# Gating each adjacency load on the landing of an earlier one

## The edit

From the seventh load on, SyncE also waits, before it issues a load, until an earlier load has landed: the one two places ahead for a pair, the one three places ahead for a single piece. The wait for the ring slots stays. The first six loads, the item loads, and the work of the other engines are as before.

```diff
+def loads_ahead(load):
+
+    return (2 if len(LOADS[load]) == 2 else 3) if load >= 6 else 0
+
+
@@ load_pieces
                 if pieces_before(pieces[-1], A_UNITS):
                     sp.wait_ge(low_done, pieces_before(pieces[-1], A_UNITS))
+                ahead = loads_ahead(load)
+                if ahead:
+                    sp.wait_ge(a_in[(load - ahead) % A_UNITS], ((load - ahead) // A_UNITS + 1) * 16)
                 source = adj_blocks[BLOCK_AT[load]:BLOCK_AT[load + 1]].rearrange("(p c) -> p c", p=P)[:, 0:cols]
                 at = raw_at(pieces[0])
                 sp.dma_start(a_ring[:, at:at + cols], source).then_inc(a_in[load % A_UNITS], 16)
```

## What the kernel has to compute

```python
h = jnp.maximum(_layernorm(x, axis=-1), 0.0)          # x: 10000 x 128
items = item_feat @ W_item.T + b_item                 # 10000 x 128
b = h @ W_user.T + b_user
x = x + relu(adj @ items + b)                         # adj: 10000 x 10000, fp32
```

## Where the time went without the edit

| what | value |
|---|---|
| time, median of 3 runs | 183.85 us (182.95 to 183.95) |
| the profiled execution's own time | 183.32 us |
| its span, slowest core (core 0) | 181.6 us; the cores lie at 179.4 to 181.6 us |
| TensorE busy (matmuls) | 171.6 us, 95% |
| VectorE busy | 141.0 us, 78% |
| ScalarE busy | 115.6 us, 64% |
| DMA queue of the loads, share of 16 engines | 93.5% |
| moved | 56.95 MB, mean 314 GB/s |
| chain that ended last | DMA 54%, TensorE 13%, VectorE 11%, ScalarE 10% |

### One profiled run, no edit

The page is one execution under the profiler, slowest core; times in us unless marked ns, Lnnn a source line. Parts: engine busy times, 40 slices in busy tenths (PEclk is TensorE's granted clock), DMA queues, the critical chain, the costliest instruction groups (busy, mean ns, idle before and its releaser), DMA issues.

```text
span 181.6 us, 2411 instructions; the slowest of 8 cores (179.4 to 181.6 us)
## 1 busy us (share of the span) xinstructions
PE 171.6 (95%) x896; PEld 142.0 (78%) x896; DVE 141.0 (78%) x138; ACT 115.6 (64%) x117; POOL 0.2 (0%) x4
## 2 busy tenths in 40 slices
PE   6767999999999999999999999999999999999993
PEld 4556888687777788888888888887878888888663
DVE  2079199677799959959797897796877979888693
ACT  3055479956998965736765565566766756857560
POOL 0000000000000000000000000000000000000000
DMA  4999999999999999999999999999999999999622
GB/s 125 263 304 339 359 321 349 328 349 342 342 324 343 353 324 344 353 332 335 310 330 350 330 344 347 335 331 346 338 333 338 337 323 341 338 338 328 219 81 83
DMA packets 10123, 56.95 MB, mean 314 GB/s; under 512 B 1136, under 2 KB 1520, under 8 KB 6400
## 3 DMA queue, kind: packets, MB, share of 16 engines
q1 hardware_dynamic: 10112, 56.81, 93.5%
HBM read 56.16 MB, written 0.64 MB: 313 GB/s over the span
## 4 chain that ended last, share of the span: by engine, by line
DMA 54%; PE 13%; DVE 11%; ACT 10%; issue 7%; SPq 2%; DVEq 0%; ACTq 0%
DMA a_ring<-adj_blocks 54%; PE sums L476 10%; DVE low_ring L392 9%; ACT high_ring L318 8%; ACT xr L366 2%; PE h_ps L469 1%; PE sums L545 1%; DVE h_sum L377 1%; SPq L288 1%; ACT tail_moving L343 1%; PE aux L506 1%; DVE tail_moving L446 1%; SPq L279 1%; ACT h_high L311 0%; DVE xo L401 0%
## 5 line engine op out<-in xcount | busy, mean ns | idle before, releaser
L392 DVE TENSOR_TENSOR low_ring<-a_ring,high_ring 128x1250 fp32r<-128x1250 f32 (+3 forms) x81 | 111.8, 1409 | 24.7 <-ACT high_ring L318 24.4
L318 ACT ACTIVATE high_ring<-a_ring 128x1250 fp32r<-128x1250 f32 (+3 forms) x81 | 94.7, 1205 | 45.2 <-DMA a_ring<-adj_blocks 45.2
L476 PE MATMUL sums<-high_ring,h_high 128*128 128x512 f32 (+1 forms) x234 | 61.1, 368 | 2.8 <-ACT high_ring L318 2.6
L476 PE MATMUL sums<-low_ring,h_high 128*128 128x512 f32 (+1 forms) x234 | 59.6, 362 | 0.8 <-DVE low_ring L392 0.6
L476 PE MATMUL sums<-high_ring,h_low 128*128 128x512 f32 (+1 forms) x234 | 59.2, 360 | 0.0
L476 PEld LDWEIGHTS sums<-high_ring,h_high 128*128 128x128 f32 x234 | 38.9, 193 | 11.3 <-issue 5.4
L476 PEld LDWEIGHTS sums<-low_ring,h_high 128*128 128x128 f32 x234 | 38.4, 191 | 11.5 <-DVE low_ring L392 5.1
L476 PEld LDWEIGHTS sums<-high_ring,h_low 128*128 128x128 f32 x234 | 39.0, 193 | 7.2
L469 PE MATMUL h_ps<-first,item_ring 128*128 128x128 f32 x144 | 18.1, 275 | 0.0
L469 PEld LDWEIGHTS h_ps<-first,item_ring 128*128 128x128 f32 x144 | 17.0, 192 | 0.5
L377 DVE TENSOR_TENSOR h_sum<-h_ps,first 128x768 f32<-128x768 f32 x13 | 12.4, 952 | 3.7 <-PE h_ps L469 3.6
(11 more groups left out here) (29 smaller groups left out, 22.9 us busy)
## 6 DMA issues: line engine op xcount, KB each, us to landing
a_ring<-adj_blocks SPq DMA_DIRECT2D x29, 1250.0 KB, 20.2
a_ring<-adj_blocks SPq DMA_DIRECT2D x14, 625.0 KB, 20.5
item_ring<-item_groups SPq DMA_DIRECT2D x12, 384.0 KB, 21.4
a_ring<-adj_blocks SPq DMA_DIRECT2D x6, 512.0 KB, 19.6
xr<-x_rows SPq DMA_DIRECT2D x1, 640.0 KB, 7.8
first<-first_cols SPq DMA_DIRECT2D x1, 512.0 KB, 5.2
out<-xo SPq DMA_DIRECT2D x2, 256.0 KB, 2.2
a_ring<-adj_blocks SPq DMA_DIRECT2D x1, 339.0 KB, 17.6
```

What stands on the lines that cost most here:

```text
L318: nc.scalar.activation(ring(high_ring, HIGH_UNITS, i), raw(i), ACT.Copy).then_inc(high_done, 1)
L392: nc.vector.tensor_tensor(ring(low_ring, LOW_UNITS, i), raw(i), ring(high_ring, HIGH_UNITS, i).bitcast(F32), ALU.subtract).then_inc(low_do ...
L476: return nc.tensor.matmul(sums[b][:, 0:WIDTHS[b]], weights[:, at:at + HID], moving[:, lo:hi], start=start, stop=stop)
```

## Expected

The prediction took the loads to bound the kernel between start-up and end (337 GB/s from 10 to 164 us). With the stream near its rate and the wait free, 183.85 - 1.2 for a more even end gave 182.6 us, range 179.8 to 187.5.

## On the chip

Change in run time: +3.9%.

| | before | with the gate |
|---|---|---|
| time, median | 183.65 us | 191.36 us |
| ratio, 95% interval | | 1.039 (1.033 to 1.045) |
| profiled execution, its span | 183.32 us, 181.6 us | 189.73 us, 187.9 us |
| spans of the cores, mean and range | 180.6 us (179.4 to 181.6) | 185.4 us (182.1 to 187.9) |

One of the four executions with the gate (192.73 us) was disturbed and is left out of the ratio, not of the median. The profiled execution was the shortest of the four, so its trace accounts for 6.4 us (189.73 against 183.32), not for the whole 7.7 us between the medians.

What follows compares the result with a forecast made beforehand.

Steps and rivals of the forecast that it cites:

- the load already in flight covers it, with some 1.9 us to spare: At each gated issue, the 3.8 us pair still queued covers a 1.9 us turnaround, leaving 1.9 us for engines running ahead.
- The wait itself, on SyncE, costs nothing: At each gated load, SyncE's added wait for an earlier landing was expected to add no time.
- The stream stays near its rate: In the main stretch, 10 to 164 us, loads were expected to keep running near 337 GB/s despite the gate.
- The gain at the end: From 168 us, evenly spread loads would end 2.2 us sooner; about half was counted, 1.2 us.
- The other side: Fast engines run dry at some 45 gated loads, 0.15 us each, giving 189.4 us; chance of slower 0.28.

## Looking back

### Why the prediction was wrong

The prediction was 182.6 us (179.8 to 187.5); the time was 191.36 us, above its range and in the other direction.

**The main cause.** With the gate, a load is issued when the engines have little left, and they lose time where one load hands over to the next. At the end of an issue the first engine had 2.1 to 2.5 us of work left on average, against 11.0 to 13.3 us before. The first packet of a pair on an engine took 586 ns instead of 489, with 36 ns more idle in front of it, while the seven packets behind it took 462 ns as before. That is 5.0 us over the pairs and single tiles, most of the 6.2 us by which the last load landed later. The first packet was long only where the engine came to it early: 988 to 1449 ns where it began within 2.0 us of the end of the issue, 487 ns where it began 2.5 us or more after it. With one pair or two single pieces more left in the queue (pairs three ahead, single pieces five ahead) the first packet took 489 ns again and the kernel 182.79 us; with one single piece fewer (only the single pieces gated, two ahead instead of three) the kernel went from 186.61 to 196.20 us.

**The step that failed: "the load already in flight covers it, with some 1.9 us to spare".** The prediction set the transfer of the one pair still in flight, 3.8 us, against a turnaround of 1.9 us for the gated issue, and took the other 1.9 us as enough for the spread between engines. The turnaround was sized too small: the 1.9 us were those of a store of 113 KB, while here a first packet was of normal length only 2.5 us or more after the end of its issue. And the spread used up what was set aside for it: the gate opens only when the last engine has landed, when the others are already into the next load. With a spread of 1.9 us on average, and up to 3.2 us in a single load, the first engine had 2.1 to 2.5 us left, no more than the 2.5 us it needed, so that nothing was to spare even on average. The cores are in line with this: the four on which an engine had less than 1.5 us left in 11 to 15% of the cases had spans of 187.1 to 187.9 us, the four with 7 to 8% had 182.1 to 184.2 us.

**"The wait itself, on SyncE, costs nothing" held**: a landing released the next issue in 0.07 us. "The stream stays near its rate" did not follow from it: 319 GB/s against 337 from 10 to 164 us on the slowest core. The DMA share hardly showed this (0.98 against 1.00), because most of the loss is booked as busy time of the first packet. That this packet waits inside for data that was asked for too late is an inference; that it alone is long, and only soon after its issue, is measured.

**The gain at the end was small, and one reading for it was wrong.** The prediction took 173.4 us for the last adjacency load; that was the fourth from the end, and the last one landed at 175.1 us on that core. The landings of the last load spread over 0.6 us with the gate, against 4.3 us. But a stream that starves its engines ends evenly and late: the last load landed at 180.3 us on average, not at 174.1. Where the gate left enough in the queue, the kernel was faster by 0.3% (0.1 to 0.5%), 0.7 us between the medians, against the 1.2 us counted.

**The other side was named with about the right price**: fast engines run dry at some 45 gated loads, 0.15 us each, 189.4 us. With only the pairs gated the 25 gated loads cost 5.4 us, 0.22 us each; with only the single pieces gated the 21 cost 3.1 us, 0.15 us each, net of what the even end gives. Most of it was not idle time, as "run dry" has it, but the long first packet (97 of 133 ns an engine and pair). Slower had a chance of only 0.28, though the choice between the two sides hung on the spread between engines, which the prediction had not measured.

The page "DMA: Bandwidth & Descriptors" of the Trainium skill (section "Why a DMA increments its semaphore by 16 and not by 1") says that a DMA's engines finish independently and only the full count means that all has landed. The trace agrees: 1.9 us passed on average between the first and the last engine of a gated pair, and a wait on the full count waits for the last.

### What to carry to other kernels

Where loads are the limit, count what the *fastest* engine still has queued at the moment of the next issue: transfer time left, less the spread between engines, less the turnaround, and take the bad cases, not the means. The turnaround that counts is the one of a load under traffic, here about 2.5 us from the end of the issue to a first packet of normal length. Here a reserve of one pair or two single pieces (3.8 us) cost 3.9%, and a reserve of two pairs or four single pieces (7.6 us) cost nothing. A DMA share near 1.00 does not prove a full queue: compare GB/s in the same stretch, or the first packet of a load with the others.

### What was not expected of the hardware

- The engines of one core drift apart: from the first to the last of them to land a pair, which takes 3.8 us at the full rate, 4.0 us pass when nothing holds them. A gate three pairs ahead leaves that as it is (4.0 us); the gate two pairs ahead narrows it (1.9 us).
- The cores end further apart with the gate: from 179.4 to 181.6 us before, from 182.1 to 187.9 us with it. In the profiled execution with the gate cores 0 and 1 had 182.2 and 187.9 us, 2 and 3 183.8 and 187.1, 4 and 5 187.9 and 182.1, 6 and 7 187.9 and 184.2: one early and one late in each two, with nearly the same sum (370.0 to 372.1 us). In the executions of 191.56 and 191.16 us this was less clear: the two lay 0.9 to 5.8 us apart, with sums of 370.3 to 377.7 us. The page "HBM Reference" of the Trainium skill (section "Specifications (TRN2)") puts two cores on one HBM domain. That a core whose engines pause leaves its bandwidth to its neighbour would fit; no run here tests it.
